# Reordering GpSimd's FFN scale, the FFN weight's set-up, the first loads and the last batch in a gated cross-attention block

## The diff under test

- GpSimd: the FFN scale of a batch moves from unit 11 of one period to unit 0 of the next, behind the split of the maxima; for the last batch VectorE computes it (`quant_scale_last`).
- The FFN weight is loaded with the first loads, set up on VectorE in the first period, and its transpose, its copy and the scale row are placed in the second period. The first loads are put in another order.
- ScalarE's gate (tanh and the bias row) is placed one step earlier, ahead of the first query copy.
- TensorE runs ten products of a matrix of ones before it waits for the first load; their result is not used.
- In the last period (t = 16) the attention's divide, transposes, output projection and residual stand earlier, and the FFN jobs of batch 14 behind them.

```diff
--- before.py
+++ after.py
@@ -157,7 +157,9 @@
 
 
         s_wq = sem("wq_loaded")
-        s_weights = sem("weights_loaded")
+        s_rhs_w = sem("ffn_weight_loaded")
+        s_wo = sem("wo_loaded")
+        s_warm = sem("ones_matrix_ready")
         s_gates = sem("gates_loaded")
         s_ident = sem("ident_ready")
         s_const = sem("constants_ready")
@@ -208,20 +210,23 @@
             10: [("k1", 3)], 11: [("qp", 3)],
         }
         FIRST_JOBS = {4: [("k0", 3)], 5: [("k1", 3)], 6: [("xt", 3)], 10: [("qp", 3)]}
-        ONCE_JOBS = {(0, 0): [("f0", 0)], (0, 8): [("f1", 0)], (1, 0): [("rt", 0)], (1, 3): [("f2", 0)],
-                     (1, 5): [("sc", 0)], (1, 6): [("f3", 0)]}
+        ONCE_JOBS = {(0, 0): [("f0", 0)], (0, 8): [("f1", 0)], (1, 3): [("f2", 0)],
+                     (1, 6): [("f3", 0)], (-2, 0): [("rt", 0)], (-2, 7): [("sc", 0)]}
         PERIODS = range(-3, NB + 2)
         START = PERIODS[0]
 
+        LAST_JOBS = {3: [("ot", -1)], 4: [("nt", -1)], 5: [("wo", -1)], 7: [("q8", -2)], 8: [("ff", -2)]}
+
         def jobs_at(t, u):
-            table = FIRST_JOBS if t == START else JOBS
+            table = FIRST_JOBS if t == START else LAST_JOBS if t == NB else JOBS
             return [(k, t + lag) for k, lag in table.get(u, []) if 0 <= t + lag < NB] + ONCE_JOBS.get((t, u), [])
 
         PENALTY_UNITS = ((-2, 8), (0, 5), (0, 11), (1, 3))
         MASK_LOADS = {(-1): (1,), 0: (2, 3)}
         MIN_UNITS = ((0, 1), (0, 9), (1, 4), (1, 7))
-        WEIGHT_UNIT, ROWS_UNIT, SCALE_UNIT = (0, 9), (1, 0), (1, 5)
+        WEIGHT_UNIT, ROWS_UNIT, SCALE_UNIT = (-3, 7), (-2, 1), (-2, 7)
         FIRST_BRANCHED = 2
+        WARM_UP = 10
 
         ROW_HEADS = (1, 2, 1, 2, 1, 1, 1, 2, 1, 2, 1, 1)
         order = [job for t in PERIODS for u in range(UNITS) for job in jobs_at(t, u)]
@@ -291,10 +296,11 @@
                     sp.wait_ge(s_st, UNITS * (b - NB4 + 1))
                 sp.dma_start(q_stack[TERMS:STACK, b % NB4, :, a, :], m_t[:, a, :]).then_inc(s_mrow[a][b % 2], 16)
 
-            load_x(0)
-            sp.dma_start(bq_sb[:], bq).then_inc(s_wq, 16)
             sp.dma_start(wq_sb[:], wq_t).then_inc(s_wq, 16)
             load_ctx(0)
+            sp.dma_start(bq_sb[:], bq).then_inc(s_wq, 16)
+            load_x(0)
+            sp.dma_start(rhs_sb[:], rhs_t).then_inc(s_rhs_w, 16)
             load_ctx(1)
             load_masks(0)
             sp.dma_start(gates[:, 0:1], g_xattn.partition_broadcast(S)).then_inc(s_gates, 16)
@@ -324,8 +330,7 @@
                 for i in MASK_LOADS.get(t, ()):
                     load_masks(i)
                 if t == 0:
-                    for dst, src in ((rhs_sb, rhs_t), (wo_sb, wo_t)):
-                        sp.dma_start(dst[:], src).then_inc(s_weights, 16)
+                    sp.dma_start(wo_sb[:], wo_t).then_inc(s_wo, 16)
                 b = t - 2
                 if NB - 2 <= b < NB:
                     sp.wait_ge(s_final, b + 1)
@@ -403,6 +408,7 @@
                 return ins
 
             def out_projection(b):
+                pe.wait_ge(s_wo, 16)
                 pe.wait_ge(s_read["nt"], b + 1)
                 for c in range(DC):
                     ins = mm(job_bank("wo", b)[0:S, 0:D], attn_t[:, c, :], wo_sb[:, c, :], c == 0, c == DC - 1)
@@ -478,7 +484,6 @@
 
             def rhs_transpose(_):
 
-                pe.wait_ge(s_weights, 32)
                 pe.wait_ge(s_rhs, 1)
                 for c in range(DC):
                     for a in range(DC):
@@ -520,6 +525,9 @@
                         for m in range(n - KC, n):
                             pv(m)
 
+            pe.wait_ge(s_warm, 1)
+            for _ in range(WARM_UP):
+                mm(st_ps[0][:, 0:P], ones[:, :], ones[:, :])
             pe.wait_ge(s_wq, 32)
             pe.wait_ge(s_ident, 2)
             pe.wait_ge(s_const, 3)
@@ -656,11 +664,10 @@
                             k_high(t + 3, 1)
                         if u == 6:
                             y_copy(t + 3)
+                            gate()
                         continue
                     if u == 0 and has(t + 2):
                         q_copy(t + 2)
-                        if t == START + 1:
-                            gate()
                     if u == 1 and has(t - 1):
                         o_copy(t - 1)
                     if u == 1 and has(t + 2):
@@ -671,11 +678,13 @@
                         v_copy(t + 2, 1)
                     if u == 5 and has(t + 3):
                         k_copy(t + 3, 0)
+                    if t == NB and u == 4:
+                        attn_copy(t - 1)
                     if u == 6 and has(t - 2):
                         q_int_copy(t - 2)
                     if u == 6 and has(t + 2):
                         v_copy(t + 2, 2)
-                    if u == 7 and has(t - 1):
+                    if u == 7 and has(t - 1) and t < NB:
                         attn_copy(t - 1)
                     if u == 7 and has(t + 3):
                         k_high(t + 3, 0)
@@ -789,6 +798,20 @@
                     dve.wait_ge(s_rstd2, b)
                 nc.vector.bn_aggr(mv2[:, :], stats2[:, :]).then_inc(s_stats2, 1)
 
+            def quant_scale_last():
+
+                b = NB - 1
+                dve.wait_ge(s_toint, b)
+                dve.wait_ge(s_rstd2, b + 1)
+                dve.wait_ge(s_amax, b + 1)
+                settle(nc.vector.tensor_scalar(amax_n[:, :], amax[:, :], rstd2[:, 0:1], AMAX_FLOOR,
+                                               ALU.mult, ALU.max))
+                dve.wait_ge(s_read["ff"], b - 1)
+                settle(nc.vector.tensor_scalar(row_scale[:, b % 2:b % 2 + 1], amax_n[:, :], 1.0 / INT8_MAX, None,
+                                               ALU.mult))
+                settle(nc.vector.reciprocal(inv_scale[:, :], row_scale[:, b % 2:b % 2 + 1]))
+                nc.vector.tensor_tensor(to_int[:, :], inv_scale[:, :], rstd2[:, :], ALU.mult).then_inc(s_toint, 1)
+
             def centre(b):
                 dve.wait_ge(s_stats2, b + 1)
                 if b >= 1:
@@ -829,7 +852,7 @@
 
             def ffn_weight():
 
-                dve.wait_ge(s_weights, 32)
+                dve.wait_ge(s_rhs_w, 16)
                 settle(nc.vector.tensor_reduce(rhs_amax[:, :], rhs_sb[:, :, :], AX_X, ALU.max,
                                                apply_absolute_value=True))
                 settle(nc.vector.tensor_scalar(rhs_scale[:, :], rhs_amax[:, :], AMAX_FLOOR, 1.0 / INT8_MAX,
@@ -868,9 +891,9 @@
             for t in PERIODS:
                 for u in range(UNITS):
                     heads = list(heads_in(u)) if has(t + 1) else []
-                    if u == 4 and has(t - 1):
+                    if u == (4 if t < NB else 1) and has(t - 1):
                         divide_by_sum(t - 1)
-                    if u == 10 and has(t - 1):
+                    if u == (10 if t < NB else 4) and has(t - 1):
                         gated_residual(t - 1)
                     for h in heads:
                         max_of_row(t + 1, h)
@@ -894,6 +917,8 @@
                         spread_of_x1(t - 1)
                     if u == 11 and has(t - 1):
                         centre(t - 1)
+                    if u == 11 and t - 1 == NB - 1:
+                        quant_scale_last()
                     if (t, u) in PENALTY_UNITS:
                         make_penalties(PENALTY_UNITS.index((t, u)))
                     if (t, u) in MIN_UNITS:
@@ -1010,7 +1035,7 @@
                 nc.gpsimd.tensor_tensor(final[:, b // 2 % 2, b % 2, :], ffn[:, :], x1[:, b % 2, :],
                                         ALU.add).then_inc(s_final, 1)
 
-            settle(nc.gpsimd.memset(ones[:, :], 1.0))
+            nc.gpsimd.memset(ones[:, :], 1.0).then_inc(s_warm, 1)
             settle(nc.gpsimd.memset(ident[:, :], 0.0))
             nc.gpsimd.affine_select(out=ident[:, :], in_=ident[:, :], compare_op=ALU.not_equal, fill=1.0,
                                     base=0, pattern=[[-1, P]], channel_multiplier=1).then_inc(s_ident, 1)
@@ -1026,6 +1051,8 @@
                 for u in range(UNITS):
                     if u == 0 and has(t):
                         split_max(t, 1)
+                    if u == 0 and has(t - 2) and t - 2 < NB - 1:
+                        quant_scale(t - 2)
                     if u == 1 and has(t + 2):
                         k_rest_of(t + 2, 1)
                     if u == 2 and has(t + 2):
@@ -1048,8 +1075,6 @@
                         rstd_of_x1(t - 1)
                     if u == 11 and has(t + 3):
                         k_low(t + 3, 0)
-                    if u == 11 and has(t - 1):
-                        quant_scale(t - 1)
 
 
 # ---- launch: one core; the host only lays the arrays out
```

## What the kernel has to compute

```python
def reference(x, ctx, mask, g_xattn, g_ffn, Wq, bq, Wo, bo, rhs):
    x = x + tanh(g_xattn[0]) * attention(layernorm(x), ctx, ctx, mask, Wq, bq, Wo, bo)
    x = x + tanh(g_ffn[0]) * ffn(layernorm(x), rhs)
    return x

def attention(q, k, v, mask, Wq, bq, Wo, bo):
    qh, kh, vh = (split_heads(a @ Wq.T + bq) for a in (q, k, v))
    scores = einsum('bhqd,bhkd->bhqk', qh, kh) / sqrt(16)
    scores = where(mask == 0, -1e9, scores)
    out = einsum('bhqk,bhkd->bhqd', softmax(scores), vh)
    return merge_heads(out) @ Wo.T + bo

def ffn(lhs, rhs):                                   # int8 product
    lhs_scale = max(absmax(lhs, axis=2), 1e-12) / 127   # one per row
    rhs_scale = max(absmax(rhs, axis=0), 1e-12) / 127   # one per column
    acc = int8(round(lhs / lhs_scale)) @ int8(round(rhs / rhs_scale))
    return acc * lhs_scale * rhs_scale
```

## The kernel as it stood

| | |
|---|---|
| median of three runs | 331.13 us (330.75 to 331.7) |
| the profiled execution, its time / its span | 330.86 us / 329.0 us |
| busy share of the span: TensorE, VectorE, ScalarE, GpSimd | 83%, 71%, 55%, 53% |
| TensorE busy, 45 to 72 us / 200 to 296 us | 19.6 of 27 us / 87.0 of 96 us |
| TensorE busy and its granted clock, 296 to 329 us | 18.7 of 33 us, 0.69 |
| GpSimd's FFN scale of one batch (four operations), 151.47 to 152.97 us | 1.5 us |
| a mask load (656.2 KB), from issue to landing | 6.8 us, median of four |

### One profiled run, no edit

One profiled execution on the slowest core, in us unless ns is written; L12 is line 12 of the kernel. 1 busy time (PEld: TensorE's weight loads), 2 busy tenths in 40 slices (PEclk: granted clock), 3 DMA queues, 4 the chain that ended last, 5 costly groups with the idle time before them and its releaser, 6 DMA issues. The chain is left out here.

```text
span 329.0 us, 9656 instructions
## 1 busy us (share of the span) xinstructions
PE 274.0 (83%) x3249; PEld 194.4 (59%) x3249; DVE 232.4 (71%) x792; ACT 182.6 (55%) x452; POOL 176.0 (53%) x428
## 2 busy tenths in 40 slices
PE   1687796499898989898989898989999898796951
PEld 1354464366666666676667676767666676574620
DVE  2148571787979787878787887878787887874242
ACT  1452565054667666667676666666757576554410
POOL 3475550363757484756666575757575747423132
PEclk9977999599999999999999999999999999988765
DMA  7897959422363636353635445545353515100100
GB/s 205 91 230 171 234 147 257 95 76 69 96 168 97 170 96 170 93 160 106 172 94 143 121 111 149 141 117 129 121 131 114 135 41 144 49 5 1 30 15 16
DMA packets 37969, 38.74 MB, mean 118 GB/s; under 512 B 17712, under 2 KB 35488, under 8 KB 37920
## 3 DMA queue, kind: packets, MB, share of 16 engines
q1 hardware_dynamic: 37920, 38.12, 45.0%
HBM read 11.57 MB, written 1.84 MB: 41 GB/s over the span
## 5 line engine op out<-in xcount | busy, mean ns | idle before, releaser
L709 DVE CUSTOM_DVE_ANT_0 masked_scores<-rows_ps,penalty 112x375 bf16<-112x375 f32 x256 | 132.4, 543 | 42.1 <-PE rows_ps L353 41.3
L556 ACT ACTIVATE p_t<-st_ps 128x448 f32<-128x448 f32 (+1 forms) x192 | 103.3, 542 | 42.3 <-PE st_ps L353 41.8
L353 PE MATMUL rows_ps<-k_stack,q_stack 96*112 96x375 bf16 x256 | 77.3, 345 | 2.2 <-DVE row_max L709 1.6
L353 PEld LDWEIGHTS st_ps<-q_stack,k_stack 99*128 99x128 bf16 x768 | 56.9, 100 | 26.8 <-ACT p_t L556 6.9
L353 PE MATMUL st_ps<-q_stack,k_stack 99*128 99x112 bf16 x768 | 70.7, 215 | 2.0 <-ACT p_t L556 0.7
L353 PE MATMUL job_ps<-ctx_sb,wq_sb 128*128 128x375 f32 x128 | 51.1, 525 | 8.3 <-DMA ctx_sb<-ctx_t_in 6.7
L353 PE MATMUL o_ps<-p_t,v_ones 128*17 128x112 f32 (+1 forms) x1536 | 52.4, 269 | 0.1
L353 PEld LDWEIGHTS o_ps<-p_t,v_ones 128*17 128x17 f32 (+1 forms) x1536 | 34.7, 100 | 12.4 <-issue 7.1
L353 PEld LDWEIGHTS rows_ps<-k_stack,q_stack 96*112 96x112 bf16 x256 | 29.5, 131 | 20.8 <-issue 9.4
L935 POOL TENSOR_TENSOR k_part<-k_rest,k_part 128x375 bf16<-128x375 f32 x32 | 28.6, 894 | 20.7 <-issue 14.1
L927 POOL TENSOR_TENSOR k_rest<-k,k_part 128x375 f32<-128x375 f32 x32 | 28.1, 879 | 19.3 <-ACT k_part L571 18.2
(11 more groups left out here) (92 smaller groups left out, 415.8 us busy)
## 6 DMA issues: line engine op xcount, KB each, us to landing
k_stack<-k_part SPq DMA_DIRECT2D x96, 192.0 KB, 2.9
ctx_sb<-ctx_t_in SPq DMA_DIRECT2D x16, 375.0 KB, 3.9
q_stack<-q_part SPq DMA_DIRECT2D x96, 56.0 KB, 2.4
mask_sb<-mask_in SPq DMA_DIRECT2D x4, 656.2 KB, 6.8
x_sb<-x_in SPq DMA_DIRECT2D x8, 224.0 KB, 3.9
out_dram<-final SPq DMA_DIRECT2D x7, 224.0 KB, 2.4
q_stack<-m_t SPq DMA_DIRECT2D x32, 5.2 KB
wq_sb<-wq_t_in SPq DMA_DIRECT2D x1, 256.0 KB, 4.0
```

What stands on the lines that cost most here:

```text
L353: return nc.tensor.matmul(out_, lhs_t, rhs, start=start, stop=stop, skip_group_check=True)
L556: nc.scalar.activation(p_t[0:CHUNK[c], n % NP_, :], st_ps[n % NT][0:CHUNK[c], 0:G * S], ACT.Exp).then_inc(s_p, 1)
L709: nc.vector.tensor_tensor_reduce(out=masked_scores[:, r % NR, :], in0=rows_ps[r % NR][0:S, 0:KEYS], in1=penalty[:, b, 0:KEYS], scale=1.0, ...
```

## On the chip

Run time went down by 8.4%.

The changed kernel takes 302.16 us, the median of four runs (301.46 to 304.17), against 330.95 us (330.75 to 331.7) for the kernel before: 28.8 us less, a ratio of 0.916 (95% interval 0.912 to 0.920). The direction was forecast; the size was not: 311 us was predicted, with 304 as the lower end of the range. The profiled execution took 304.17 us, with a span of 302.4 us; it was the longest of the four.

A forecast was written before the change was run, and what follows sets the result against it. TensorE and VectorE drive each other in steady batches, with two single stalls and the start on the same chain. 331.1 - 14 - 8.5 + 2.5 - 1 = 310 us; predicted 311 us, range 304 to 320.

The forecast's parts named there:

- That discount: TensorE's waits for GpSimd's split: three score banks let TensorE run only a little ahead, so 14 of 20.2 us counted.
- the term of 14 us: GpSimd splits the second half of the row maxima before the FFN scale: 14 of TensorE's 20.2 us of waits gained.
- The danger that the prediction named: Later scale holds VectorE's rounding about 1.5 us per batch; with mask waits and the start's loss, 334 us; slower 0.02.
- The early weight: VectorE mid-stream: 8.5 us wait for FFN weights and some 3 us set-up go, about 3 come back; net 8.5 us.
- the given-back part: VectorE's third penalty waits for its mask, queued just ahead of the weights: about 3 of 11.5 us come back.
- The start: Gate ahead of the query copy waits for the bias row; copy begins near 17 us, first row scores slip 2.5 us.
- The last batch: Reordered last batch gives 1 us, as VectorE still waits for the preceding batch's FFN product.
- The first term: GpSimd's split ahead of the FFN scale: 14 of TensorE's 20.2 us of waits gained.

## Afterwards

### Why the prediction was wrong in its size

**The main cause of the gain is GpSimd's order, and it was mis-sized.** TensorE waited 20.2 us for GpSimd's split of the row maxima, which stood behind the FFN scale. The prediction counted 14 of them as gained: VectorE had room to follow, but the three PSUM banks for row scores were to let TensorE run only a little ahead. That discount is the step that failed. With nothing but the new order in the kernel before, the time fell from 329.4 to 311.4 us, and the 16 divides by the sum came 20.2 us closer together, first to last; with the old order put back into the changed kernel it took 323.46 us instead of 302.16, with 20.6 us of these waits.

Little was given back. Between the first divide and the residual of batch 14 the waits for the split fell from 19.7 to 0.7 us, and up to the last of these transposes the stretch is 18.2 us shorter; with what follows there, the term of 14 us measured 20.3 us. TensorE's matmuls waited 1.3 us for score banks in the whole span, 1.6 before; its weight loads, which run beside them, 6.6 and 5.9. The row that spoke for it was there beforehand: VectorE stood 41.3 us waiting for row scores, twice the wait that was removed, which the prediction read as room and then discounted. In the long stretch of batches these waits fell from 33.0 to 20.8 us, before and then after:

```profile
DVE masked_scores L709 <- PE rows_ps L353: 33.0, 66, 1.1
```

```profile
DVE masked_scores L718 <- PE rows_ps L358: 20.8, 52, 1.4
```

TensorE went from 91% to 98% busy there, and VectorE still had time to spare. The danger that the prediction named, the later scale holding up VectorE's rounding in every batch, did not come about: VectorE waited for that scale 3.5 us in the whole span, 5.5 before.

**A part of the 20 us is clock.** The last of the waits for the split was 2.70 us long, and the granted clock behind it was 0.50 for 3.6 us and averaged 0.65 from 302 to 311 us: TensorE's 24 value products took 1.32 us where they take 0.77 at the full clock. In the changed kernel that wait is 0.72 us and the granted clock of the same work stays at 1.00. With the order alone these were 0.71 and 0.77 us, at 1.00; with the old order put back, 2.69 and 1.32 us, at 0.50. This is the same piece of both traces, before and then after, each with a row of a window (its length, the busy us of TensorE, its weight loads, VectorE, ScalarE and GpSimd, and then the granted clock):

```profile
301.91 0.25 PE L387 MATMUL job_ps<-ident_bf,m_part 112*24 112x112 bf16 x1 [2.70 <-POOL m_part L963]
...
303.44 1.32 PE L353 MATMUL o_ps<-p_t,v_ones 128*17 128x112 f32 x24
```

```profile
301.91:305.50 3.59, 3.59 (x42) 2.71 (x43) 0.68 (x2) 1.32 (x4) 0.00 (x0) 0.50 0.01 2
```

```profile
278.27 0.21 PE L392 MATMUL job_ps<-ident_bf,m_part 112*24 112x112 bf16 x1 [0.72 <-POOL m_part L988]
...
279.15 0.77 PE L358 MATMUL o_ps<-p_t,v_ones 128*17 128x112 f32 x24
```

```profile
278.27:281.00 2.73, 2.23 (x42) 1.63 (x43) 1.17 (x4) 1.65 (x4) 1.22 (x4) 1.00 0.01 2
```

From this transpose to the residual of batch 14 it is 8.8 us before and 6.6 us after, 2.1 us that the prediction did not count; in the two runs with one edit it is 6.6 with the new order and 8.4 with the old. The Trainium skill (TensorE: Matmul & The Clock Gate, Part 1: The HAM clock gate) states that the array runs at one of two clocks, 1.2 GHz after idleness and 2.4 GHz after activity. The granted clocks of 0.50 and 1.00 agree with that, and so does the ratio of 1.32 to 0.77 us, as far as work that is not all array time can show it.

**The early weight was sized nearly right.** Predicted were 11.5 us removed, 3 of them given back as the third penalty's wait for its mask, 8.5 net. Between the minimum of the second masks and the first divide the two traces differ by 9.7 us, with 1.1 us of wait for that mask: the given-back part is as forecast in kind and smaller. With the weight's load and set-up put back late the kernel took 310.15 us, 8.0 us more than the changed kernel; its start was 2.8 us earlier in the trace, and the stretch behind it 8.2 us longer.

**The start was right in kind; its size and its reason were off.** The prediction said that the gate (tanh and the scaled bias row, on ScalarE) ahead of the first query copy would wait for the bias row, queued behind 256 KB more, until near 17 us, at a cost of 2.5 us. The copy began at 17.25 us, 2.8 us later than before, but the first row scores slipped by 4.8 us in the profiled run, which was 2 us slower than the median. Most of the other 2 us is clock, which the sum did not have: from the copy to the first row scores it was 11.0 us at a granted clock of 0.53, and 9.0 us at 0.81 before. The same start with only GpSimd's old order put back needed 8.8 us at 0.74, so this part differs between executions. The same key products in the changed kernel, and with the old order put back:

```profile
24.34 2.87 PE L358 MATMUL job_ps<-ctx_sb,wq_sb 128*128 128x375 f32 x4 [0.20 <-DVE scale_row L884]
```

```profile
22.50 1.53 PE L358 MATMUL job_ps<-ctx_sb,wq_sb 128*128 128x375 f32 x4 [0.39 <-DVE scale_row L884]
```

The gate's place ahead of the copy was not what cost the time: with the gate put back behind the copy it was 304.02 us, no better, since the gate then held the value copies for the same bias row. With the gate moved behind the value copies too the kernel took 300.88 us; the first row scores came at 23.91 us and waited for the query parts' DMA instead. Nor does all of a late start reach the batches. In the changed kernel, with the gate behind the copy, and without the products of ones, the first row scores came at 28.21, 27.12 and 26.44 us, and the first divide at 64.0, 64.2 and 64.1 us.

That whatever stands behind a waiting instruction on ScalarE is held is what the traces show, with 6.2 us of wait in front of the query copy. The Trainium skill (TensorE: Matmul & The Clock Gate, Architectural detail: the array is 16× 32×32, not 1× 128×128) states it as a strict first-in first-out queue on ScalarE and VectorE, and the traces agree.

**The last batch gave what was forecast.** From the residual of batch 14 to the end it is 17.5 us after and 18.3 before, 0.8 us against 1 predicted; no run tried this part alone.

With the terms as the two traces have them the sum reads -20.3 for the long stretch, -9.7 for the stretch of the weight, +4.2 for the start and -0.8 for the end, -26.6 us in all; predicted were -14, -8.5, +2.5 and -1. The first term alone fell 6.3 us short; the sum lacked 5.6 us in all for this trace, as the other misses nearly cancel. The forecast of 311 us missed the median by 8.8 us: it was rounded up by 0.9 from its sum, and the medians lie 2.2 us further apart than the traces, which no trace places.

### What to carry to other kernels

When one engine's in-order list is held by a short chain on another, compare the wait with the idle time of the engines that follow. Here they waited for the held engine by more than the wait (41.3 us against 20.2), and the whole wait was gained, not a share. On the helper engine, put the operation that the busiest engine waits for ahead of one with slack. A load that a single early instruction needs held everything behind that instruction on its engine; moving it past one consumer only changed who waited.

### What the runs showed of the hardware

A small load can be among the last to land: the 112 KB bias row, issued behind larger loads, took 9.2 to 11.8 us from issue to landing in the eight profiled runs, 11.2 both in the kernel before and in the changed one. From issue and duration it landed between 14.5 and 17.1 us in the five with the 256 KB weight among the first loads, and between 14.0 and 15.8 us in the three without. The ranges overlap, and with the same first loads it was 15.8 us in the kernel before and 14.0 with only GpSimd's order changed. So it is not shown that the weight ahead of it made the bias row late.
